# Cross steps with maxima on four banks and most services behind value products

## The diff under test

- The maxima take four banks (0, 1, 5, 6) instead of three, and VectorE takes the maxima of two heads in two adjacent banks with one operation of 1,024 elements, in odd slots.
- The services go through bank C, except the outputs of the last batches (13 to 15) and their turn back, and the weights of the causal layer are turned there too. New waits on TensorE order the users of that bank.
- The services change slots: key projection of a later batch 15 to 0 (one batch number per step as before), outputs 1 to 2, maxima 3 to 5, query 5 to 8, back-turn 7 to 10, values 9 to 12, causal weights 11 to 14. VectorE's and ScalarE's work on them moves along. The steps without a current batch and the last ones have slots of their own.
- The first causal entries start some slots later: the turn of x in slot 12 instead of 6 of step 14, its query in slot 14 instead of 9.

```diff
@@ -129,19 +129,43 @@
         psum = stack.enter_context(nc.psum_tensor("psum", [P, 8, BANK], F32))
         BANK_PV, BANK_A, BANK_B, BANK_C = 4, 5, 6, 7
-        bank_max = [0, BANK_A, BANK_B]
+        bank_max = [0, 1, BANK_A, BANK_B]
         BANK_D = 1
+        JOINED = B - 3
+        class Slots:
+            def __init__(self, s):
+                late = s.c - 2 >= JOINED
+                alone = s.c < 0
+                self.outputs = 1 if late else 2
+                self.scale = (3, 5) if late else (2, 2)
+                self.back = 7 if late else 10
+                self.add = 9 if late else 10
+                self.maxima = 3 if late or s.c < 2 else 5
+                self.xn = 3 if alone else 6
+                self.q = 5 if alone else 8
+                self.values = 9 if alone else 12
+                self.v_sum = 11 if alone else 14
+                self.high = 9 if alone else 10
+                self.mid = 12 if alone else 13
         def bank_max_f(b, n):
             return BANK_D if b.c >= 1 and n % 2 else 0
         def bank_outputs(b):
+            if b.c < JOINED:
+                return BANK_C
             return BANK_PV if b.c == B - 1 else BANK_D
         def bank_back(b):
+            if b.c < JOINED:
+                return BANK_C
             return BANK_B if b.c == B - 1 else BANK_D
         bank_exp = [2, 3]
@@ -612,8 +636,10 @@
                     pe.wait_ge(S["qk_copied"], b.times(2, 1))
                 mm(psum[:, BANK_C, 0:C], wT[:, 0, :], xn[:, :], start=True, stop=True).then_inc(S["qk_mm"], 1)
-            def project_v(b):
+            def project_v(b, out_b):
                 pe.wait_ge(S["qk_copied"], b.times(2, 2))
+                if live(out_b):
+                    pe.wait_ge(S["x_updated"], out_b.times(1, 1))
                 for t in range(PT):
                     last = mm(psum[:, BANK_C, t * P:(t + 1) * P], ctx[:, b.slot(RING), t * P:(t + 1) * P], wT[:, 2, :],
                               start=True, stop=True)
@@ -633,13 +659,21 @@
                 if t == PT - 1:
                     last.then_inc(S["scores_max"], 1)
+            def bank_c_free(s):
+                pe.wait_ge(S["v_added"], min(s.c + 4, B))
+                if K_AHEAD <= s.c + 4 < B:
+                    pe.wait_ge(S["qk_copied"], 2 * (s.c + 4) + 1)
+                if ffn_weights_due(s + -1) is not None:
+                    pe.wait_ge(S["wf_copied"], min(PT * (ffn_weights_due(s + -1) + 1), 3 * PT + 1))
             def turn_max(b):
                 pe.wait_ge(S["max_split"], b.times(1, 1))
-                pe.wait_ge(S["v_added"], min(b.c + 4, B))
-                if K_AHEAD <= b.c + 4 < B:
-                    pe.wait_ge(S["qk_copied"], 2 * (b.c + 4) + 1)
+                bank_c_free(b)
+                if live(b + -2) and bank_outputs(b + -2) == BANK_C:
+                    pe.wait_ge(S["attn_normed"], b.times(1, -1))
                 if b.c == B - 1:
                     pe.wait_ge(S["f_q_copied"], 1)
                 nc.tensor.transpose(psum[0:MAX_LEVELS * H * PT, BANK_C, 0:P // 2].bitcast(BF16),
@@ -682,6 +716,10 @@
                 reached(pe, S["x_updated"], b, 1)
                 pe.wait_ge(S["pv_copied"], b.times(1, 1))
+                if bank_outputs(b) == BANK_C:
+                    bank_c_free(b + 2)
+                if bank_outputs(b) == BANK_D:
+                    pe.wait_ge(S["max_taken"], H * B)
                 for t in range(PT):
                     for r in range(2):
                         n = t * 2 + r
@@ -692,6 +730,9 @@
             def turn_back(b):
                 pe.wait_ge(S["attn_normed"], b.times(1, 1))
+                if bank_back(b) == BANK_C:
+                    pe.wait_ge(S["maxT_copied"], b.times(1, 3))
+                    pe.wait_ge(S["qk_copied"], 2 * min(b.c + 3 + 4, B))
                 if b.c == B - 1:
                     pe.wait_ge(S["f_xnT"], 4)
                 for t in range(PT):
...
@@ -736,32 +779,33 @@
                             value_product(b, q, j // 2)
                     if place(s, h) == (-2, 3):
                         f_project_v(Batch(0))
-                    if h == 3 and live(s):
+                    if h == 0 and K_AHEAD <= s.c + 4 < B:
+                        if ffn_weights_due(s + -1) is not None:
+                            pe.wait_ge(S["wf_copied"], min(PT * (ffn_weights_due(s + -1) + 1), 3 * PT + 1))
+                        project_k(s + 4, Batch(-1))
+                    if h == slots.maxima and live(s):
                         turn_max(s)
-                    if h == 11 and ffn_weights_due(s) is not None:
+                    if h == 14 and ffn_weights_due(s) is not None:
                         turn_ffn_weights(s, ffn_weights_due(s))
                     for new in entering(s):
-                        if h == 5:
+                        if h == slots.q:
                             if new.c < K_AHEAD:
                                 project_k(new, s)
                             project_q(new, s if live(s) else None)
-                        if h == 9:
-                            project_v(new)
-                    if h == H - 1 and K_AHEAD <= s.c + 5 < B:
-                        project_k(s + 5, Batch(-1))
+                        if h == slots.values:
+                            project_v(new, out_b)
                     if h == 7 and s.c == -4:
                         turn_mask()
-                    if h == 1 and live(out_b) and out_b.c < B - 1:
-                        if ffn_weights_due(s + -1) is not None:
-                            pe.wait_ge(S["wf_copied"], min(PT * (ffn_weights_due(s + -1) + 1), 3 * PT + 1))
+                    if h == slots.outputs and live(out_b) and out_b.c < B - 1:
                         turn_outputs(out_b)
-                    if h == 7 and live(out_b):
+                    if h == slots.back and live(out_b):
                         turn_back(out_b)
                     at = place(s, h)
-                    if at == (-3, 6):
+                    if at == (-3, 12):
                         pe.wait_ge(S["causal_ready"], 1)
+                        pe.wait_ge(S["x_updated"], JOINED)
                         f_turn_x(Batch(0))
-                    if at == (-3, 9):
+                    if at == (-3, 14):
                         f_project_q(Batch(0))
                     if at == (-2, 2):
                         pe.wait_ge(S["max_taken"], H * B)
...
@@ -1003,18 +1048,18 @@
                             reached(act, S["pv_done"], b, 4, quad - 1)
                         nc.scalar.activation(probs[:, quad % 2, j, :], psum[:, bank_exp[e % 2], :], ACT.Exp)\
                             .then_inc(S["exp_done"], 1)
-                    if h == 3 and live(s):
+                    if h == slots.maxima and live(s):
                         copy_max(s)
                         if s.c < FROM_SP:
                             load_max(act, s)
-                    if h == 13 and ffn_weights_due(s) is not None:
+                    if h == 15 and ffn_weights_due(s) is not None:
                         copy_ffn_weights(ffn_weights_due(s))
                     for new in entering(s):
-                        if h == 5:
+                        if h == slots.q:
                             if new.c < K_AHEAD:
                                 copy_projection(new, 1)
                             copy_projection(new, 0)
-                        n = h - 9
+                        n = h - slots.high
                         if n in (0, 1):
                             if n == 0:
                                 if new.c >= 2:
@@ -1022,12 +1067,12 @@
                                     act.wait_ge(levels_out[last.slot()], last.uses(LEVEL_DMAS * DMA, LEVEL_DMAS * DMA))
                                 act.wait_ge(S["qk_masked"], new.times(1, 1))
                             copy(qk_levels[:, new.slot(), n, 0, :], qk_f[:, n, :]).then_inc(S["qk_high"], 1)
-                        n = h - 12
+                        n = h - slots.mid
                         if n in (0, 1):
                             if n == 0:
                                 act.wait_ge(S["qk_resid"], new.times(1, 1))
                             copy(qk_levels[:, new.slot(), n, 1, :], qk_rest[:, n, :]).then_inc(S["qk_mid"], 1)
-                    if h == 0 and K_AHEAD <= s.c + 4 < B:
+                    if h == 1 and K_AHEAD <= s.c + 4 < B:
                         copy_projection(s + 4, 1)
                     if h == 7 and s.c == -3:
                         act.wait_ge(S["qk_low"], 1)
...
@@ -1245,12 +1291,12 @@
                 if live(s):
                     split_part(1, split)
                 for h in range(H):
-                    if live(nxt):
+                    if h % 2 and live(nxt):
+                        first = bank_max[nxt.times(H, h - 1) % len(bank_max)]
                         dve.wait_ge(S["scores_max"], nxt.times(H, h + 1))
```

(35 more changed lines are left out.)

## The computation

```python
# cross attention; x (16, 128, 256), ctx (16, 128, 256), HEADS = 16, HEAD_DIM = 8
q = einsum('oc,bct->bot', Wq, layernorm(x)) + bq[None, :, None]
k = einsum('oc,bcs->bos', Wk, ctx) + bk[None, :, None]
v = einsum('oc,bcs->bos', Wv, ctx) + bv[None, :, None]
dot = einsum('bhdt,bhds->bhts', q, k) / sqrt(HEAD_DIM)      # 16 heads of 256 x 256
mask = target_mask[:, :, :, None] * source_mask[:, :, None, :]
dot = mask * dot - (1.0 - mask) * 1e6
amap = softmax(dot, axis=-1) * mask
x = x + tanh(g_xattn) * einsum('bhts,bhds->bhdt', amap, v)
...
# causal attention; gating picks one head of k and v per row
gating = softmax(layernorm(x) @ W_gate.T); indicator = one_hot(argmax(gating))
k_shared = einsum('bth,bthd->btd', indicator, k)
v_shared = einsum('bth,bthd->btd', indicator * max(gating), v)
x = x + tanh(g_ffn) * softmax(causal(q @ k_shared.T / 4)) @ v_shared
```

## Where the time went without the edit

| | before |
|---|---|
| time, median of 3 runs | 406.52 us (405.78 to 406.89) |
| the profiled execution's own time | 407.83 us |
| its span | 406.1 us |
| TensorE (PE) busy | 361.4 us, 89% |
| VectorE (DVE) busy | 339.8 us, 84% |
| ScalarE (ACT) busy | 274.3 us, 68% |
| GpSimd (POOL) busy | 174.3 us, 43% |
| granted TensorE clock, mean | 0.989 |

### Its profile

One profiled execution on the slowest core, in us unless ns is written; L12 is line 12 of the kernel. 1 busy time (PEld: TensorE's weight loads), 2 busy tenths in 40 slices (PEclk: granted clock), 3 DMA queues, 4 the chain that ended last, 5 costly groups with the idle time before them and its releaser, 6 DMA issues.

```text
span 406.1 us, 9347 instructions
## 1 busy us (share of the span) xinstructions
PE 361.4 (89%) x3206; PEld 169.6 (42%) x3206; DVE 339.8 (84%) x833; ACT 274.3 (68%) x622; POOL 174.3 (43%) x330
## 2 busy tenths in 40 slices
PE   4628898999999999999999999999999989999864
PEld 2313323333343334333333334455565656555521
DVE  4568887999999999999999994368999999999851
ACT  2322158888888888988888776756666666667542
POOL 1875344254424433444120020215665666567533
PEclk9999999999999999999999999999999999999995
DMA  4497798978755757685466002202333234323400
GB/s 133 126 179 151 163 203 194 214 154 185 173 136 114 173 139 172 128 191 134 116 120 132 11 3 60 60 1 61 87 85 108 74 81 103 105 75 91 125 27 26
DMA packets 61173, 46.82 MB, mean 115 GB/s; under 512 B 19174, under 2 KB 56504, under 8 KB 61128
## 3 DMA queue, kind: packets, MB, share of 16 engines
q1 hardware_dynamic: 59740, 45.62, 48.3%
q10 hardware_dynamic: 1388, 0.62, 0.6%
HBM read 27.84 MB, written 17.92 MB: 113 GB/s over the span
## 4 chain that ended last, share of the span: by engine, by line
PE 41%; DVE 20%; DMA 10%; issue 9%; ACT 7%; SPq 6%; POOL 5%; ACTq 1%; POOLq 0%
PE psum L630 12%; PE psum L673 12%; DVE neg_max_f L1367 6%; ACT probs L1004 4%; DMA pairs<-qk_levels 3%; DMA qf_stack<-maxf_rows 3%; PE psum L658 3%; PE psum L688 2%; DVE neg_max L1250 2%; DVE kv_sel L1417 2%; DMA qf_levels<-qf_lev 2%; DMA stacks<-aug_pairs 2%; POOL qk_f L521 2%; SPq L430 1%; PE psum L604 1%
## 5 line engine op out<-in xcount | busy, mean ns | idle before, releaser
L1250 DVE TENSOR_REDUCE neg_max<-psum 128x2 f32<-128x512 f32 x256 | 166.6, 683 | 17.2 <-PE psum L630 16.5
L1004 ACT ACTIVATE probs<-psum 128x512 f32<-128x512 f32 x256 | 149.0, 599 | 37.1 <-PE psum L658 34.5
L630 PE MATMUL psum<-stacks 54*128 54x256 bf16 x512 | 101.3, 291 | 16.0 <-DMA stacks<-aug_pairs 6.2
L658 PE MATMUL psum<-stacks 56*128 56x256 bf16 x512 | 98.6, 279 | 0.6 <-ACT probs L1004 0.3
L673 PE MATMUL psum<-probs,v_cols 128*32 128x256 f32 x1024 | 82.7, 395 | 1.1 <-ACT pv_out L937 0.5
L630 PEld LDWEIGHTS psum<-stacks 54*128 54x128 bf16 x512 | 30.5, 96 | 94.9 <-DVE neg_max L1250 46.5
L1367 DVE TENSOR_REDUCE neg_max_f<-psum 128x4 f32<-128x512 f32 x64 | 42.4, 680 | 8.8 <-PE psum L861 8.6
L521 POOL TENSOR_TENSOR qk_f<-qk_raw,mask_all 128x512 f32<-128x512 f32 x16 | 20.3, 1272 | 64.7 <-ACT qk_raw L937 64.7
L552 POOL TENSOR_SCALAR_AFFINE_SELECT probs_f<-probs_f 128x512 f32<-128x512 f32 x64 | 39.7, 639 | 8.4 <-ACT probs_f L1139 7.3
L1139 ACT ACTIVATE probs_f<-psum 128x512 f32<-128x512 f32 x64 | 37.7, 594 | 6.9 <-PE psum L876 5.0
L561 POOL TENSOR_TENSOR qf_rest<-qf_f,qf_lev 128x256 f32<-128x256 f32 x16 | 10.7, 671 | 55.1 <-ACT qf_lev L937 55.1
(11 more groups left out here) (124 smaller groups left out, 569.1 us busy)
## 6 DMA issues: line engine op xcount, KB each, us to landing
stacks<-pairs SPq DMA_DIRECT2D x32, 384.0 KB
pairs<-qk_levels SPq DMA_DIRECT2D x31, 192.0 KB, 2.3
pairs<-qk_levels SPq DMA_DIRECT2D x31, 128.0 KB, 2.3
qf_levels<-qf_lev SPq DMA_DIRECT2D x32, 96.0 KB, 1.9
qf_stack<-qf_levels SPq DMA_DIRECT2D x16, 192.0 KB, 2.9
xs<-in_x SPq DMA_DIRECT2D x16, 128.0 KB, 4.2
ctx<-in_ctx SPq DMA_DIRECT2D x16, 128.0 KB, 2.4
mask_all<-in_mask_Bx1x_fk SPq DMA_DIRECT2D x16, 128.0 KB, 4.1
```

The costliest lines, as they stand in the source:

```text
L630: last = mm(psum[:, bank_max[b.times(H, h) % len(bank_max)], t * C:(t + 1) * C], stacks[first:first + MAX_X, b.slot(RING), 0, h // 2, t * ...
L658: last = mm(psum[:, bank_exp[h % 2], t * C:(t + 1) * C], stacks[first:first + ROWS_X, b.slot(RING), 1, h // 2, t * P:(t + 1) * P], stacks[ ...
L1004: nc.scalar.activation(probs[:, quad % 2, j, :], psum[:, bank_exp[e % 2], :], ACT.Exp)\
L1250: v.tensor_reduce(out=neg_max[:, nxt.slot(), h % 2, h // 2 * PT:(h // 2 + 1) * PT], in_=psum[:, bank_max[nxt.times(H, h) % len(bank_max)], ...
```

## Timing with the edit

The edit cost 4.8% of the run time.

The changed kernel takes 426.31 us (median of 4 runs, 424.94 to 429.9) against 406.18 us before: a ratio of 1.0479, 95% interval 1.0434 to 1.0525. It is slower by 20 us. The profiled execution took 426.0 us, its span is 424.2 us.

The account below looks back on a forecast made before the run. VectorE and TensorE together were taken to bound the middle steps; about 0.5 us saved on both in each of 16 steps gives at best 8 us, less a third 5.5 us: 401 us, range 396.5 to 406 us.

Parts of the forecast that it names:

- VectorE and TensorE bound the middle steps: Middle steps: of 13.20 us TensorE is busy 12.95 and VectorE 12.55, so only unloading both alike moves the step.
- A joined maximum takes 1.14 us from start to start in place of 1.20: VectorE's maxima: one operation for two heads, eight times a step, saves about 0.5 us of VectorE a step.
- A service behind a value product saves 0.11 us: TensorE's reordered services: 0.53 us in place of 0.64 for a projection; five save about 0.5 us a step.
- A third of the gain goes to coarser handovers and the shared bank: Discount for banks returned in twos and services sharing one bank: from at best 8 us to 5.5 us gained.
- The other side: Service bank: handover chain makes TensorE wait 0.6 us a step beyond the gain, ending near 410 us; chance of slower 0.15.
- Nothing gained in the causal steps: Causal steps: no gain, since their first entries only start some heads later with room to spare.

## Afterwards

### Why the prediction was wrong

The prediction was 401 us, faster; the kernel became 20 us slower (426.3 against 406.2 us).

**Main cause: TensorE waits at handovers that the prediction took as a small discount. The four banks for the maxima leave one bank for all services, whose users then wait on each other's readers; the joined maximum gives its banks back late; and the slots to which the services moved cost about as much again as the shared bank.** Added one after the other and measured: the new slots, with two service banks and single maxima, 414.2 us (+7.7 over 406.5); with the one service bank and four banks of maxima, 421.6 us (+7.4); with the joined maximum, 426.3 us (+4.7). In the 13 steps of batches 2 to 14 the same three parts are 5.7, 6.9 and 7.2 us, so none of them is the small one; some 2 us of the loss of the first two kernels lie in an earlier step, in which TensorE stayed slow for longer. With the one bank and nearly the old slots the kernel took 434.0 us with single maxima and 429.8 us with joined ones, so with this bank the old slots are no way out. In a plain step after, TensorE stands 1.97 us in five waits where it had none of 0.15 us or more, and its other time is 12.82 us against 13.15: 13.15 - 0.33 + 1.97 = 14.79 us.

Point by point:

- *VectorE and TensorE bound the middle steps, so both must be unloaded.* No run tested this by itself. It counted busy time alone, and after the change neither engine is full: VectorE is busy 12.82 us and TensorE 12.80 us of a step of 14.79. In the last of these steps (205 to 245 us) the prediction let VectorE lead with 37.60 us of 40; TensorE was busy 37.65 us there, so neither led.
- *A joined maximum takes 1.14 us from start to start in place of 1.20, 0.5 us a step.* The size of the operation is right: 1.13 us measured, about 0.6 us a step. But VectorE's busy time did not fall by that, 12.82 us in the plain step against 12.55 before, because the CAST behind the maxima takes 1.11 us there in place of 0.18 (with nearly the old slots it takes 0.18 us, and VectorE's whole busy time is 333.6 us against 339.8 before). And it bought nothing: in the slots of the change the kernel with single maxima is 4.7 us faster, because heads 2 and 3 are taken together behind the scaling of the outputs and TensorE waits 0.63 us for their banks.
- *A service behind a value product saves 0.11 us, five of them 0.5 us a step.* The mechanism is wrong, and the gain 0.33 us. The projection takes 0.63 us behind the value product as it did between scores (0.64 us); what shortens is the scores behind some services, two heads in 0.54 us where each took 0.32 us. Over a step the order gave back 0.33 us (12.82 against 13.15), and the other kernels with these slots agree: 13.84 less 1.02 us of waits, 13.42 less 0.58 and 14.26 less 1.42 are all 12.8 us. The Trainium skill states in TensorEngine Tiling (Array Packing), Key Properties, that changing the tiling mode drains TensorE; scores, value products and services have three shapes of tile here, and the new order has fewer changes between them. The 0.33 us go in that direction, but the trace does not show that this is the cause: two heads side by side behind a value product, with no change of shape between them, take 0.63 us both before (175.81 to 176.44) and after (201.13 to 201.76), no less than two single ones. No run changed the tiling alone.
- *A third of the gain goes to coarser handovers and the shared bank, 5.5 us are left.* This is the step that failed. The handovers were taken as a discount of 2.5 us on the gain and not laid out in time; the shared bank and the joined maximum cost 12.1 us (7.4 and 4.7). And the move to other slots was booked as a gain alone, where it cost 7.7 us. In a plain step the waits of TensorE are: from the slots 0.40 us (the first value product, for the copy out of its bank) and twice for ScalarE's exponentials (0.39 us, and 0.23 us, which is 0.16 us after); from the shared bank 0.39 us (the outputs, for ScalarE's copy of the key in their bank); from the joined maximum 0.63 us (head 6, for the maxima of heads 2 and 3).
- *The other side: one handover per service in the one bank, 0.6 us a step beyond the gain, 410 us.* The mechanism is real but is one of three. The shared bank added 0.42 us to a plain step and 1.30 us to one with weights, 7.4 us in all; what the prediction had as the whole risk left out the slots and put the joined maximum with the gain. The sum does not come out either: 0.6 us in each of 16 steps is 9.6 us, and 406.5 + 9.6 = 416, not 410.
- *Steps with causal weights were not looked at.* They lost more per step than plain ones, 1.95 us (16.16 against 14.21) against 1.64. In the shared bank the weights' turn waited 0.75 us for VectorE to read the values, and the next key 0.85 us for ScalarE to copy the weights. With two service banks, the same slots and single maxima such a step took 14.27 us, with the one bank 15.57 us, and with joined maxima 16.16 us: two thirds of the loss there are the bank.
- *The key projection's move was not priced.* It had filled the time in which ScalarE catches up and empties the value bank. Put back with two service banks it took a plain step from 13.84 to 13.42 us and the kernel from 414.2 to 410.7 us. Put back in the shared bank it shortened plain steps to 13.99 us and lengthened three of those with weights to 17.6 to 19.0 us, 430.1 us in all, part of it at a lower granted clock.
- *Nothing gained in the causal steps.* From the last CAST of maxima to the end of the span the kernel before takes 162.9 us and after 160.5 us, 2.4 us less. The six kernels of the experiments take 160.8 to 162.4 us there, and no run shows what the difference is due to.

What stays open: with the new slots, two banks and the key back, TensorE still waits 0.24 us in a plain step for ScalarE's exponentials and 0.34 us for VectorE to read the values before the key. The first falls where the level copies of query and key stand, but no run moved those copies. The kernel is then still 0.75% slower than before (410.7 against 407.5 us beside it).

### What to carry to other kernels

When two engines each fill a step to 95% or more, a bank or buffer that is taken from one user and shared among others must be priced by listing, for each user, who reads the buffer last before it and when; the 0.4 to 0.6 us that such a handover cost here is more than the 0.07 us that joining two operations saves. Work that stands in a slot may be there to cover another engine's copy: before moving it, look at what the engine would wait for next. Joining two operations also shifts everything that stands between them, by one operation; whether it helps is decided there, and here it gave 3 to 4 us in one order and lost 4.7 us in another. And a profile split by stretches can turn a ranking: by whole times the joined operation was the smallest of three costs, in the steps themselves it was not.

### What was not expected of the hardware

The order of the same matmuls changed TensorE's time: two heads of scores side by side behind a query projection take 0.54 us (202.96 to 203.50 after), behind a value product 0.63 us (201.13 to 201.76), and a head between two other kinds of work about 0.32 us (167.30 to 167.62 before). Why the first pair is shorter is open.

VectorE's CAST of the maxima, 128x32 elements, takes 0.18 to 0.29 us in most plain steps and up to 1.11 us in others. In the cases below it starts while GpSimd (POOL) adds the levels, and ends 0.03 us behind that addition. After, and then a weights step of before:

```profile
194.76 1.11 DVE L1236 CAST max_levels<-neg_max 128x32 bf16<-128x32 f32 x1
194.68 1.16 POOL L559 TENSOR_TENSOR qk_levels<-qk_rest,qk_levels 128x512 bf16<-128x512 f32 x1
...
125.28 1.01 DVE L1191 CAST max_levels<-neg_max 128x32 bf16<-128x32 f32 x1
125.10 1.16 POOL L535 TENSOR_TENSOR qk_levels<-qk_rest,qk_levels 128x512 bf16<-128x512 f32 x1 [1.37 <-ACT qk_levels L937]
```

In the plain step of before the addition runs from 165.69 to 166.85 us and the CAST at 166.93 takes 0.18 us. With nearly the old slots and joined maxima the addition ends at 197.93 us and the CAST at 198.37 takes 0.18 us. The long CAST is no part of the 20 us in the plain step shown: VectorE stands idle for 0.51 us behind it, waiting for the outputs.

The granted clock did not tell TensorE's speed in the first steps. From 44 to 60 us the records show 1.00, the 2.4 GHz level, before and 0.50, the 1.2 GHz level, after; the same value product takes 1.08 us in both. Before and after:

```profile
55.52 1.08 PE L673 MATMUL psum<-probs,v_cols 128*32 128x256 f32 x8
```
```profile
55.49 1.08 PE L707 MATMUL psum<-probs,v_cols 128*32 128x256 f32 x8
```

Later both take 0.64 us. The second step's CAST stands at 55.70 us before and 55.27 us after, so up to there the lower reading costs nothing. The next value product shows a little of it: 0.64 us at 59.76 before, 1.03 us at 59.80 after. With the new slots alone the value product at 65.71 us still takes 1.08 us, at a recorded clock of 1.00 from 56 to 68 us.

The wait of 0.36 us of the key projection for VectorE's reading of the values, with that projection back at the end of slot 15 and one service bank, is one between different halves of a bank: the key is written to columns 256 to 511 while columns 0 to 255 are read. The Trainium skill, in PSUM — Partial Sum Buffer, PSUM bank collisions raise a hardware error, gives as a rule to guard by bank and quadrant of partitions and not by address. No run here dropped such a wait; it shows only what keeping it costs.
